# First attention of a four-layer kernel: where the maximum searches stand, two more banks for the last scores, and later places for the reciprocals

### What does this kernel compute?

```python
x = x + 0.5 * _L0_ffn_ref(_layernorm(x), ...)
x = x + _L0_attn_ref(_layernorm(x), ...)
x = x + 0.5 * _L0_ffn_ref(_layernorm(x), ...)
...
def _L0_attn_ref(x, w_qkv, b_qkv, w_out, b_out):
    qkv = x @ w_qkv.T + b_qkv
    q, k, v = jnp.split(qkv, 3, axis=-1)          # 16 heads of 8, rotary on q and k
    scores = jnp.einsum('bhsd,bhtd->bhst', q, k) / jnp.sqrt(8)
    scores = jnp.where(causal, scores, -jnp.inf)
    attn = jax.nn.softmax(scores, axis=-1)
    out = jnp.einsum('bhst,bhtd->bhsd', attn, v)
    return out @ w_out.T + b_out
```

### What does the change do?

Searches stand 24 slots ahead instead of 32 (1.2 groups instead of 1.6). Once the ring has used its second pair of banks for the last time (behind the last search), banks 3 and 4 join the banks of the score units. The reciprocals of the row sums, the two DMAs behind them, the multiplication on GpSimd and the output projection stand 4.4 to 5.0 planned us later.

```diff
-    LEAD_SLOTS = 32
+    LEAD_SLOTS = 24
...
-            items.append((found_at[4 * b + 3][half] + 19.0, ("out", b, half)))
+            items.append((found_at[4 * b + 3][half] + 24.0, ("out", b, half)))
...
+    ODD_LAST = items[RING_ODD - 1][0]
     score_at, score_before, score_used = [], [], {5: -2, 6: -1}
-    for u in range(AT_EXPS):
+    for u, (_, _, when_, _, _) in enumerate(units()):
+        if 3 not in score_used and when_ > ODD_LAST + 3.0:
+            score_used[3], score_used[4] = -4, -3
         if u == 16:
             score_used[0] = -1
...
             elif score_at[u] == 0:
                 eng.wait_ge(*normed(("at", NC_ - 1)))
+            elif score_at[u] in (3, 4):
+                eng.wait_ge(s.ring_free, RING_ODD)
             else:
...
-                yield when + 9.0
+                yield when + 13.6
                 eng.wait_ge(s.den_rec, k + 1)
...
-                yield when + 12.2
+                yield when + 16.8
                 eng.wait_ge(s.rec_out, 16 * (k + 1))
...
     def dve_found(eng):
         for k, when in halves_of_batches():
-            yield when + 7.8
+            yield when + 12.4
...
     def pool_found(eng):
         for k, when in halves_of_batches():
-            yield when + 16.0
+            yield when + 20.6
```

### What did one profiled run look like?

One profiled execution on the slowest core, in us unless ns is written; L12 is line 12 of the kernel. 1 busy time (PEld: TensorE's weight loads), 2 busy tenths in 40 slices (PEclk: granted clock), 3 DMA queues, 4 the chain that ended last, 5 costly groups with the idle time before them and its releaser, 6 DMA issues. The chain is left out here.

```text
span 3395.6 us, 44007 instructions
## 1 busy us (share of the span) xinstructions
PE 2999.0 (88%) x14270; PEld 1862.1 (55%) x14270; DVE 2418.6 (71%) x5355; ACT 1986.3 (58%) x3394; POOL 848.6 (25%) x947
## 2 busy tenths in 40 slices
PE   7998889898999997789988788788999998799998
PEld 5766333332777663246554333345577766677776
DVE  5666778784555777778766887867777777577776
ACT  4442667676444445444445666634577776377776
POOL 1020433322000000000002766631133332033332
PEclk8999999998999998889998889899999999799999
DMA  2001112220100330013333222214311110001111
GB/s 88 1 16 32 51 59 67 72 62 31 34 1 1 117 101 7 0 50 99 101 117 104 92 87 80 92 61 131 113 50 34 43 45 9 19 29 51 41 35 53
DMA packets 117869, 193.38 MB, mean 57 GB/s; under 512 B 18396, under 2 KB 31132, under 8 KB 117512
## 3 DMA queue, kind: packets, MB, share of 16 engines
q1 hardware_dynamic: 116056, 187.68, 17.5%
q10 hardware_dynamic: 1584, 2.88, 0.2%
HBM read 172.23 MB, written 18.25 MB: 56 GB/s over the span
## 5 line engine op out<-in xcount | busy, mean ns | idle before, releaser
L420 POOL TENSOR_TENSOR norm_rstd<-norm_rstd,minus_half 128x4 f32<-128x4 f32 (+1 forms) x136 | 176.3, 1296 | 1364.5 <-DVE norm_rstd L407 1354.3
L2510 ACT ACTIVATE main_tiles_r<-banks,feature_cols 128x512 fp32r<-128x512 f32 x512 | 352.8, 689 | 187.7 <-PE banks L262 166.0
L2518 DVE TENSOR_TENSOR main_tiles_r<-main_tiles,main_tiles_r 128x512 fp32r<-128x512 f32 x512 | 382.9, 763 | 68.0 <-ACT main_tiles L2511 66.2
L986 DVE TENSOR_REDUCE gate_scratch<-banks 128x2 f32<-128x1024 f32 (+2 forms) x320 | 344.5, 1112 | 83.4 <-PE banks L251 48.2
L1140 ACT ACTIVATE main_tiles<-banks 128x512 f32<-128x512 f32 (+1 forms) x608 | 316.6, 578 | 137.2 <-PE banks L1121 94.6
L260 PE MATMUL banks<-normed_pairs,moe_weights 128*128 128x512 f32 x740 | 368.4, 498 | 12.9 <-ACT main_tiles L2511 6.5
L2555 POOL TENSOR_TENSOR normed<-normed,main_tiles 128x512 f32<-128x512 f32 x128 | 217.6, 1700 | 532.7 <-DVE main_tiles L2544 532.7
L2511 ACT ACTIVATE main_tiles<-banks,feature_cols 128x512 f32<-128x512 f32 x512 | 349.8, 683 | 0.0
L260 PE MATMUL banks<-main_tiles_r,moe_weights 128*128 128x512 f32 x700 | 308.2, 440 | 31.8 <-DVE main_tiles_r L2518 26.9
L262 PE MATMUL banks<-normed_pairs,moe_weights 128*128 128x512 f32 x740 | 292.1, 395 | 0.0
L261 PE MATMUL banks<-normed_pairs,moe_weights 128*128 128x512 f32 x740 | 291.8, 394 | 0.0
(11 more groups left out here) (376 smaller groups left out, 6686.6 us busy)
## 6 DMA issues: line engine op xcount, KB each, us to landing
main_tiles<-gates_d SPq DMA_DIRECT2D x400, 256.0 KB, 3.3
mamba_tiles<-c_rows_d SPq DMA_DIRECT2D x92, 256.0 KB, 3.3
spare_nat<-c_rows_d SPq DMA_DIRECT2D x36, 256.0 KB, 3.4
found_d<-main_tiles SPq DMA_DIRECT2D x32, 256.0 KB, 2.0
parts_d<-bf_parts SPq DMA_DIRECT2D x48, 128.0 KB, 1.8
q_stacks<-parts_d SPq DMA_DIRECT2D x192, 32.0 KB
k_stacks<-parts_d SPq DMA_DIRECT2D x192, 32.0 KB
weight_staging<-in_w SPq DMA_DIRECT2D x22, 256.0 KB, 3.8
```

The costliest lines, as they stand in the source:

```text
L420: eng.tensor_tensor(rstd[:, k, 1, 0:w], rstd[:, k, 0, 0:w], minus_half[:, 0:w], ALU.pow).then_inc(s.norm_pow)
L986: eng.tensor_reduce(o.rearrange("p (n s) -> p s n", s=2)[:, :, j0:j0 + per], psum[:, b0:b0 + 2, 0:per * (k1 - k0)].rearrange("p s (n c) -> ...
L2510: eng.activation(pair_3(j)[0], psum[:, 2 + j % 2, :], ACT.Relu, bias=bias)
L2518: eng.tensor_tensor(lo, h3_of(j), hi.bitcast(F32), ALU.subtract).then_inc(s.m3_lo)
```

### How fast was the old version?

| | before |
|---|---|
| median of three runs | 3399.37 us |
| profiled execution: its own time, its span | 3397.28 us, 3395.6 us |
| PE, DVE, ACT, POOL busy over the span | 88%, 71%, 58%, 25% |
| first exponential of the attention | 348.18 us |
| last search's maximum begins after 782 and is done by | 785.6 us |
| last exponential of the attention ends | 831.8 us |
| ACT busy with exponentials, 672 to 699 us | 20.38 of 27 us |
| DVE busy with search maxima, 672 to 699 us | 22.30 of 27 us |

### What was expected?

The prediction took no engine to be full through the attention, with the loop of three score banks setting the pace; -4 - 8 - 2 + 7, about -7 us, gave 3392 us, range 3376 to 3408.

### Faster or slower?

The edit hardly moved the run time (-0.34%).

The changed kernel takes 3384.11 us (median of five, 3381.13 to 3391.74) against 3399.18 us; the ratio is 0.9966 (95% interval 0.9955 to 0.9977), that is 0.34% faster. The profiled execution took 3384.11 us with a span of 3382.4 us, 13.2 us less than before.

| stretch of the two profiled executions | before | after | difference |
|---|---|---|---|
| start of the first exponential | 348.18 us | 344.24 us | -3.9 |
| from there to the first exponential of the last group | 452.23 us | 450.42 us | -1.8 |
| from there to the end of the last exponential | 31.36 us | 23.15 us | -8.2 |
| of this, the first eleven units | 8.55 us | 7.31 us | -1.2 |
| of this, the last 27 units | 22.82 us | 15.83 us | -7.0 |

The account below looks back on a forecast made before the run.

Parts of the forecast that it names:

- the loop of score banks sets the pace: Attention: no engine is full; scores wait for exponentials to free one of three banks, exponentials wait for scores.
- the banks' term: Behind the last search: banks 3 and 4 joining saves half of ScalarE's idle time there, about 4 us.
- eight searches fewer in the feed-forward: Feed-forward's end: 4 us of TensorE waits and some 4 us of matmuls go, ending about 8 us earlier.
- 7 us lost at the groups' first scores: Attention: TensorE may stand about 1 us at each of 16 groups awaiting maxima, partly covered; about 7 us lost.
- 2 us from later reciprocals: Later reciprocals take away VectorE waits on DMAs, saving about 2 us.

### Why was the prediction right, and which terms were off?

The forecast was 3392 us, 7 us faster; 3384 us came, 0.34% or 11.6 us less, inside the range. The main cause is the pair of PSUM banks that joins the score units at the attention's end: with the banks alone the kernel took 0.9971 of the time before (0.9960 to 0.9982), about 9.9 us less, of the 0.9966 (0.9955 to 0.9977) of the whole change. The shorter lead alone gave 0.9984 (0.9975 to 0.9993), the later reciprocals alone 1.0009 (0.9999 to 1.0019). That the sum came so near is partly luck: its terms were -4, -8 and -2 us with 7 lost, and the traces show about -8 at the end and -4 ahead of the attention, nothing from the reciprocals, and a loss of about 5.5 us that a better clock in the changed kernel's profile hid (0.98 before and 1.00 after, from the first exponential to the last group). (A group is four heads of one batch, 16 in all, counted from 0; a unit is one score with its exponential, 38 to a group.)

- **Right: the loop of score banks sets the pace.** A score waits for an exponential to free a bank, and behind the scores of a step (four units) TensorE does 1.07 us of row matmuls in which no score is made. At the whole clock a step of four exponentials took 2.94 us with two banks, 2.45 with three and 2.0 with four, and 2.0 is ScalarE's own pace (ten exponentials in 5.00 us without idle time).
- **Mis-sized: the banks' term, 4 us forecast.** The last group got 8.2 us shorter (31.36 to 23.15 us), 7.0 of them in the last 27 units. The forecast took three banks for the whole end and gave the new ones half of ScalarE's idle time. But bank 0 leaves the scores 27 units before the end, so those ran on two banks, and the new pair made four of them.
- **Missed: TensorE's clock.** In the kernel before it was 0.51 from 814 to 821 us, mostly the 1.2 GHz level, behind 5 us in which TensorE was busy 3.03 and otherwise stood, mostly for banks; the eight row matmuls then took 1.93 instead of 1.07 us and a step 4.24 instead of 2.94. In the changed kernel and with the banks alone it was 1.00, the 2.4 GHz level, through the last group. The Trainium skill, page "TensorE: Matmul & The Clock Gate", section "A second HAM failure mode: psum-queue depth-cycling", tells of a kernel whose TensorE idles between groups of matmuls as it cycles through PSUM banks, so that its clock goes back and forth; these traces agree (0.51 before, 1.00 after). How the 8.2 us split between loop and clock is an estimate. The group's first eleven units took 8.55 us in the kernel before, at a clock of 0.79 from 801 to 809 us, and 7.50 with the later reciprocals alone, with the same banks at 1.00: about 1 us is clock there. In the last 27 units the low clock cost 1.3 us in one step of the kernel before and part of the step ahead of it, so 1 to 2.5 us. The rest, some 5 to 6 us, is the loop. With two banks and added matmuls that nobody reads, which kept the clock at 0.92, the last 27 units still took 22.52 us; with three banks they took 22.29 us at a mean clock of 0.69 and 18.61 with such matmuls at the whole clock.
- **Right in kind, half in size: eight searches fewer in the feed-forward, 8 us forecast.** The first exponential came 3.9 us earlier. The last two of the eight feed-forward chunks took 71.9 us in both kernels with the short lead and 75.7 to 78.1 in the six with the long one. The last chunk but one ended 6.0 us earlier, and the last took 2.0 us longer (34.6 against 32.6): part of what was gained ahead of the last chunk was lost again in it.
- **Near in size, wrong in how: 7 us lost at the groups' first scores.** The forecast had TensorE wait about 1 us for the maxima's way back at each of 16 groups. It waited for the returned row at five of the 16 first scores, 3.2 us in all, 0.9 us at most, and ScalarE's idle time ahead of the group's first exponential rose from 0.8 to between 1.0 and 1.2 us at the three with the longest waits, in groups 10, 11 and 15. Yet twelve groups that can be compared at the whole clock were 5.5 us longer in all than with the old lead and places: the one from group 9's first exponential to group 10's took 33.2 instead of 31.8 us, five others without such a wait at their end 0.3 to 0.9 us more, and groups 3, 7 and 11, the last of their batches, 0.2 us less. With the lead of 24 alone eleven such groups were 3.3 us longer, so most of the loss is the lead's. The forecast held that the eight searches moved into these groups cost little there; which work in them takes the time was not isolated.
- **Wrong: 2 us from later reciprocals.** The step that failed is from the wait to the time. VectorE's waits for the row sums' DMA, 4.4 us in the kernel before (1.0 with the banks alone), were gone both with the later reciprocals alone and in the changed kernel, but alone they gained nothing (1.0009). The output projection, which moved with them, now stands right ahead of the first scores of groups 5, 9 and 13, where ScalarE idled 1.7 us in the changed kernel and 0.7 with the shorter lead alone; whether that is what ate the gain is not shown. Groups 4 and 8, at changes of batch, can't settle more: they took 34.0 to 38.6 us in kernels with the same order there, 34.0 to 34.3 at a clock of 1.00 and 35.6 to 38.6 at 0.91 to 0.95. What decides in which of them the clock falls was not isolated.

The three parts alone give -9.9 - 5.4 + 3.1 = -12.2 us by their ratios, the change -11.6. Each has an interval of some 3 us or more to either side, so that an interplay of a few us can't be ruled out. One place where they do meet: with the short lead the searches end later and the new banks join later, and the second half of the group before the last took 12.88 us instead of the 10.74 with banks alone.

### What carries over to other kernels?

Where two engines hand PSUM banks round in a loop, count the banks at every stage, its end included, and read the reading engine's idle time per step: at the whole clock it was 0.72 us with two banks here, 0.39 with three and none with four, and banks of a ring that has finished are free to be added. A wait of TensorE can cost twice, once for itself and once through a clock that is lower behind it, so look at the granted clock of the same stretch before pricing the wait. One profile is not enough where the clock falls at different places: compare the stretch over kernels whose order there is the same, and only where the clock was the same. And a wait taken away need not be time gained: 4.4 us of VectorE's waits went here, and the kernel was no faster by them.

### What did the runs show of the hardware?

Three banks at a mean clock of 0.69 were hardly better than two at 0.92 (22.29 against 22.52 us for 27 units). Matmuls into a free bank that nobody reads kept the clock of the three-bank kernel at 1.00 and made its last 27 units 3.7 us quicker although they add work to TensorE; they cost 1.5 us in the group ahead. The ratio of that run to the kernel before, 0.9974, is close to that with both banks and no such matmuls, 0.9971. Groups of some 26 to 32 us through which the clock was 1.00 took the same time to within 0.3 us in kernels with the same order there; the same groups at 0.91 to 0.95 took 1 to 4.4 us more.
